# Gate and up matmuls of an expert tile taken one after the other, each with its own count

## The chip, the cores and the metric

The kernel runs on one core of one Trainium2 chip. The metric is the device time of one execution in microseconds (us), lower is better. The kernel before took 2155.87 us, the median of three runs (2154.51 to 2159.94).

## The reference

The whole is one layer on 4096 token rows of 512 numbers: an adapted projection, then a mixture of experts with a shared feed-forward part, and the input added at the end. What matters here is the mixture:

```python
scores = jax.nn.softmax(x @ gate_w.T, axis=-1)
topk_w, topk_idx = jax.lax.top_k(scores, TOP_K)          # 6 of 64 experts
...
buf = jnp.zeros((E, C, D), x.dtype).at[se, pos_c].add(jnp.where(valid[:, None], x[st], jnp.zeros((), x.dtype)))
g = jnp.einsum('ecd,efd->ecf', buf, w_gate)               # 352 columns
u = jnp.einsum('ecd,efd->ecf', buf, w_up)                 # 352 columns
eo = jnp.einsum('ecf,edf->ecd', jax.nn.silu(g) * u, w_down)
gathered = eo[se, pos_c] * (sw * valid.astype(sw.dtype))[:, None]
y = jnp.zeros_like(x).at[st].add(gathered).reshape(B, S, D)
```

## The kernel before

The program has two parts. The first (up to about 603 us) computes the projection, the routing and the shared feed-forward part and writes a table of tiles. The second, which the change touches, works through 223 tiles. A tile is up to 128 token rows of one expert; an expert has between one and a few tiles, and the 64 experts follow one another. Each engine has a loop of its own over the tiles, and the loops meet only at semaphores, which count tiles.

Every product of two float32 matrices is made of three matmuls (`split_mm`, L107 to L111): each factor is split into a high part and a low part, and high times high, high times low and low times high are added up in one accumulator. An accumulator is a bank of PSUM: `g_ps` for gate, `u_ps` for up, `xt_ps` and `ht_ps` for transposes, `o_ps` for the down product.

For tile g the engines do this:

- TensorE (`expert`, L1111) takes `gate_up(g)`, `transpose_rows(g+1)`, `down(g-1)` and `transpose_h(g)`, in this order. `gate_up` (L1094) waits for `xgh_ready` and `xgl_ready`, the two parts of the tile's rows, and issues 24 matmuls: for each of four chunks k of the 512 inputs three into `g_ps` and then three into `u_ps`. The last of the 24 counts up `gu_done`. `transpose_rows` (L1078) waits for the gathered rows `xg` and makes 4 transposes into `xt_ps`. `down` (L1084) waits for `hh_ready` and `hl_ready` of the tile before and makes 9 matmuls into `o_ps`. `transpose_h` (L1105) waits for `hm_ready` and makes 3 transposes into `ht_ps`.
- ScalarE (`slot`, L997) waits for `gu_done`, takes the silu of `g_ps` into `gs` (L999), copies `xt_ps` into the high part `xgh` of the next tile's rows (L982), waits for `th_done` and copies `ht_ps` into `hh` (L1004, L1005), and then splits chunks of the weights of a coming expert (L995, 512 chunks in all).
- VectorE (`slot`, L1046) waits for `silu_done`, multiplies `gs` by `u_ps` into `hm` (L1048), forms the low part `xgl` of the next rows (L1023), scales the result of `down(g-1)` into `eo` (`weigh`, L1027 to L1038, which waits for `d_done` and for the write of an earlier tile, `added`), forms `hl` (L1055, L1056) and the low parts of the weights (L1043).
- GpSimd (L961 to L965) gathers the rows of a later tile into the one buffer `xg` (L921), after `tx_done` has said that the buffer was read, and adds the rows `eo` of a finished tile to the output in DRAM (L948).
- SyncE loads the weights of the experts (L105), once `wl_ready` says that the place is free.

Each engine takes its instructions in the order written; no planner is involved.

Of the kernel before, what the change touches and what calls it, by code (L numbers as in the profile page):

```python
# [7 lines left out]
KD = D // P  # L8
E, TOPK = 64, 6
F = 352  # L10
# [29 lines left out]
def moe_kernel(nc, xT, xn, WT, AT, BT, scal, idx, gwT, cst, pad, shw, wE, out):  # L40
# [12 lines left out]
    with top:  # L53
# [3 lines left out]
        def ps(ctx, name, shape=(P, 512), dt=f32):  # L57
            return ctx.enter_context(nc.psum_tensor(name, list(shape), dt))

        def sem(name):  # L60
            return top.enter_context(nc.semaphore(name))
# [45 lines left out]
        def split_mm(out_, lh, ll, rh, rl, first, last):  # L107

            nc.tensor.matmul(out_, lh, rh, start=first, stop=False)  # L109
            nc.tensor.matmul(out_, lh, rl, start=False, stop=False)  # L110
            return nc.tensor.matmul(out_, ll, rh, start=False, stop=last)  # L111


        with ExitStack() as ctx:
# [5 lines left out]
            o = 4 * FS  # L120
# [4 lines left out]
            o = WROW + NCOL  # L125
# [733 lines left out]
        with ExitStack() as ctx:  # L859
# [6 lines left out]
            tail = sb(ctx, "tail", [P, 1])  # L866
            g_ps, u_ps, xt_ps, ht_ps, o_ps = (ps(ctx, n) for n in ("g_ps", "u_ps", "xt_ps", "ht_ps", "o_ps"))
            tx_done = sem("tx_done")
            xgh_ready, xgl_ready, gu_done, silu_done = sem("xgh_ready"), sem("xgl_ready"), sem("gu_done"), sem("silu_done")
            hm_ready, th_done, hh_ready, hl_ready = sem("hm_ready"), sem("th_done"), sem("hh_ready"), sem("hl_ready")  # L870
            d_done, eo_ready, idxd_ready = sem("d_done"), sem("eo_ready"), sem("idxd_ready")
            eo_zeroed = sem("eo_zeroed")
# [3 lines left out]
            def field(eng, g, f, lo, hi):  # L876
                return eng.value_load(tab[0:1, bass.ds(g * NF + f, 1)], min_val=lo, max_val=hi)  # L877

            def tiles(eng):
                return eng.value_load(tot[0:1, 0:1], min_val=E, max_val=E * CT)  # L880

            def last_tile(eng):
                return eng.value_load(tot[0:1, 1:2], min_val=E - 3, max_val=E * CT - 3) + 2

            with nc.Block() as block:
# [90 lines left out]
                @block.scalar  # L976
                def _(act):
                    total = tiles(act)

                    def rows_hi(g):  # L980
                        act.wait_ge(tx_done, g + 1)
                        act.copy(xgh[:], xt_ps[:]).then_inc(xgh_ready, 1)  # L982

                    rows_hi(0)

                    def split_weights(g, word, fresh):

                        qb = act.snap(word & 1023)
                        act.wait_ge(w_loaded, ((qb >> (NCH.bit_length() - 1)) + 1) * (16 * NLD))
                        if not fresh:  # L990


                            act.wait_ge(d_done, (word >> 20) + g)
                        with act.Fori(qb, (word >> 10) & 1023) as q:
                            act.copy(wh16[:, q % (2 * NCH), :], raw16[:, q % (2 * NCH), :]).then_inc(wh_ready, 1)  # L995

                    def slot(g, last=False):  # L997
                        act.wait_ge(gu_done, g + 1)
                        act.activation(gs[:], g_ps[:, 0:F], ACT.Silu).then_inc(silu_done, 1)  # L999
                        if not last:  # L1000
                            rows_hi(g + 1)
                            word = field(act, g + 1, T_WORD, 0, (1 << 21) - 1)
                        act.wait_ge(th_done, g + 1)
                        act.copy(hh[:, 0:2 * P], ht_ps[:, 0:2 * P])  # L1004
                        act.copy(hh[0:96, 2 * P:3 * P], ht_ps[0:96, 2 * P:3 * P]).then_inc(hh_ready, 1)  # L1005
                        if not last:

                            split_weights(g + 1, word, False)

                    split_weights(0, field(act, 0, T_WORD, 0, (1 << 21) - 1), True)  # L1010
                    slot(0)
                    with act.Fori(1, total - 1) as g:
                        slot(g)
                    slot(last_tile(act), True)

                @block.vector
                def _(dve):
                    total = tiles(dve)
                    dve.sem_inc(d_done, 1)

                    def rows_lo(g):
                        dve.wait_ge(xgh_ready, g + 1)
                        dve.tensor_tensor(xgl[:], xt_ps[:], xgh[:], ALU.subtract).then_inc(xgl_ready, 1)  # L1023

                    rows_lo(0)

                    def weigh(g, reused=True):  # L1027
                        col = field(dve, g, T_COL, 0, (1 << 18) - 1) & 511
                        dve.wait_ge(d_done, g + 2)
                        if not reused:  # L1030
                            dve.wait_ge(added[0], 16)
                            dve.wait_ge(added[1], 16)
                        else:

                            dve.wait_ge(added[0], 16 * (g >> 1) + 16)
                            dve.wait_ge(added[1], 16 * ((g - 1) >> 1) + 16)
                        dve.tensor_scalar(eo[:, bass.ds((g & 1) * D, D)], o_ps[:], wT[:, bass.ds(col, 1)], None,  # L1037
                                          ALU.mult).then_inc(eo_ready, 1)  # L1038

                    def split_weights(word):  # L1040
                        with dve.Fori(word & 1023, (word >> 10) & 1023) as q:
                            dve.wait_ge(wh_ready, q + 1)
                            dve.tensor_tensor(wl16[:, q % (2 * NCH), :], raw16[:, q % (2 * NCH), :], wh16[:, q % (2 * NCH), :],  # L1043
                                              ALU.subtract).then_inc(wl_ready, 1)

                    def slot(g, first=False, reused=True, last=False):  # L1046
                        dve.wait_ge(silu_done, g + 1)
                        dve.tensor_tensor(hm[:], gs[:], u_ps[:, 0:F], ALU.mult).then_inc(hm_ready, 1)  # L1048
                        if not last:
                            rows_lo(g + 1)  # L1050
                            word = field(dve, g + 1, T_WORD, 0, (1 << 21) - 1)
                        if not first:
                            weigh(g - 1, reused)
                        dve.wait_ge(hh_ready, g + 1)
                        dve.tensor_tensor(hl[:, 0:2 * P], ht_ps[:, 0:2 * P], hh[:, 0:2 * P], ALU.subtract)  # L1055
                        dve.tensor_tensor(hl[0:96, 2 * P:3 * P], ht_ps[0:96, 2 * P:3 * P], hh[0:96, 2 * P:3 * P],  # L1056
                                          ALU.subtract).then_inc(hl_ready, 1)
                        if not last:
                            split_weights(word)

                    dve.memset(eo[:], 0.0).then_inc(eo_zeroed, 1)
                    split_weights(field(dve, 0, T_WORD, 0, (1 << 21) - 1))
                    slot(0, first=True)
                    slot(1, reused=False)
                    slot(2, reused=False)
                    with dve.Fori(3, total - 1) as g:
                        slot(g)
                    last = last_tile(dve)
                    slot(last, last=True)
                    weigh(last)  # L1070

                    dve.memset(tail[:], 0.0).then_inc(eo_ready, 1)

                @block.tensor
                def _(pe):
# [18 lines left out]
                    def gate_up(g, par):  # L1094

                        pe.wait_ge(xgh_ready, g + 1)
                        pe.wait_ge(xgl_ready, g + 1)
                        for k in range(KD):
                            for o, dst in ((0, g_ps), (F, u_ps)):
                                a = par * WROW + GU0 + k * 2 * F + o  # L1100
                                last = split_mm(dst[:, 0:F], xgh[:, k * P:(k + 1) * P], xgl[:, k * P:(k + 1) * P],
                                                wh[:, a:a + F], wl[:, a:a + F], k == 0, k == KD - 1)
                        last.then_inc(gu_done, 1)

                    def transpose_h(g):  # L1105
                        pe.wait_ge(hm_ready, g + 1)
# [83 lines left out]
```

## Time and profile before

| what | us |
|---|---|
| median of three runs | 2155.87 |
| lowest and highest run | 2154.51, 2159.94 |
| the profiled execution's own time | 2153.87 |
| its span, first to last instruction | 2152.1 |
| TensorE busy in it | 2100.2 |
| VectorE busy | 1181.2 |
| GpSimd busy | 894.6 |
| ScalarE busy | 819.7 |

The profile is one execution on the chip. A row of a timeline gives the start, the duration, the engine, the line and what is written from what; in brackets stands the idle time of the engine before it and what ended that. PE is TensorE, PEld its weight loads, DVE VectorE, ACT ScalarE, POOL GpSimd. Matmuls are pipelined and their ends are modelled, so that the record of one matmul (0.32 us) runs into the next; the step from start to start is what one costs.

### The profile page before, as it was taken

How to read it: one execution, taken by the hardware profiler on the slowest of the kernel's cores; microseconds unless marked ns; L12 is line 12 of the kernel's file. 1: busy time of each engine (PE TensorE's matmuls, PEld its weight loads, DVE VectorE, ACT ScalarE, POOL GpSimd, SP SyncE). 2: the span in 40 equal slices, each digit the busy share in tenths (PEclk: the TensorE clock that was granted, in tenths of full speed). 3: DMA queues.
4: the chain of work that ended last, by engine and by line, in shares of the span. 5: the costliest groups of instructions: out<-in, count | busy, mean ns of one | idle time of the engine just before them, and what ended most of it. 6: DMA issues, size and time to landing. Idle time of an engine off the chain costs nothing.

```text
span 2152.1 us, 49650 instructions
## 1 busy us (share of the span) xinstructions
PE 2100.2 (98%) x11667; PEld 1858.5 (86%) x11668; DVE 1181.2 (55%) x2338; ACT 819.7 (38%) x1712; POOL 894.6 (42%) x1131
## 2 busy tenths in 40 slices
PE   8999999999979999999999999999999999999996
PEld 7787777777769999999999999999999999999996
DVE  6888522223335555556555555556555556555653
ACT  4443211112224344444444443444444444444442
POOL 2777760000024444444444444444444444444444
PEclk9999999999989999999999999999999999999998
DMA  5444221111357676777777666777677777777764
GB/s 191 158 148 149 65 84 58 58 58 58 102 156 179 153 179 161 168 172 180 178 172 171 161 161 160 167 171 182 163 170 186 180 172 172 172 173 174 182 140 73
DMA packets 123112, 320.53 MB, mean 149 GB/s; under 512 B 20562, under 2 KB 29522, under 8 KB 121875
## 3 DMA queue, kind: packets, MB, share of 16 engines
q1 hardware_dynamic: 66402, 201.80, 29.6%
q0 software_dynamic: 56688, 118.46, 29.5%
q8 instruction: 11, 0.18, 0.0%
q14 instruction: 11, 0.08, 0.0%
HBM read 234.54 MB, written 86.18 MB: 149 GB/s over the span
## 4 chain that ended last, share of the span: by engine, by line
PE 66%; DMA 4%; issue 1%; POOLq 0%; POOL 0%; DVE 0%; DVEq 0%; ACT 0%
PE o_ps L109 7%; PE o_ps L111 7%; PE o_ps L110 7%; PE g_ps L109 7%; PE u_ps L111 6%; PE g_ps L111 6%; PE g_ps L110 6%; PE u_ps L110 6%; PE u_ps L109 6%; PE xt_ps L1081 4%; PE ht_ps L1108 3%; DMA out_dram<-eo,idxd 2%; DMA xg<-H_rows,idxc 2%; POOLq L877 0%; DVE xgl L1023 0%
## 5 line engine op out<-in xcount | busy, mean ns | idle before, releaser
L948 POOL DMA_INDIRECT out_dram<-eo,idxd x224 | 365.2, 1630 | 283.9 <-DVE eo L1037 193.3
L921 POOL DMA_INDIRECT xg<-H_rows,idxc x224 | 226.0, 1009 | 486.8 <-PE xt_ps L1081 248.9
L1037 DVE TENSOR_SCALAR eo<-o_ps,wT 128x512 f32 (+1 forms) x223 | 167.5, 751 | 403.3 <-DMA out_dram<-eo,idxd 238.9
L1043 DVE TENSOR_TENSOR wl<-w_raw,wh x512 | 343.4, 714 | 5.4 <-ACT wh L995 5.3
L109 PE MATMUL g_ps<-wh,xgh 128*128 128x352 f32 x892 | 306.9, 344 | 2.4 <-DVE xgl L1023 1.8
L995 ACT CAST wh<-w_raw x512 | 302.7, 645 | 8.5 <-DMA w_raw<-wE_dram 6.4
L109 PE MATMUL o_ps<-wh,hh 128*128 128x512 f32 (+1 forms) x669 | 285.8, 427 | 11.7 <-DVE hl L1056 11.7
L111 PE MATMUL g_ps<-wh,xgl 128*128 128x352 f32 x892 | 288.6, 323 | 0.0
L111 PE MATMUL u_ps<-wh,xgl 128*128 128x352 f32 x892 | 288.3, 323 | 0.0
L110 PE MATMUL u_ps<-wl,xgh 128*128 128x352 f32 x892 | 288.2, 323 | 0.0
L110 PE MATMUL g_ps<-wl,xgh 128*128 128x352 f32 x892 | 288.1, 323 | 0.0
L109 PE MATMUL u_ps<-wh,xgh 128*128 128x352 f32 x892 | 287.2, 322 | 0.0
L999 ACT ACTIVATE gs<-g_ps 128x352 f32<-128x352 f32 x223 | 103.4, 464 | 439.2 <-PE u_ps L111 439.2
L111 PE MATMUL o_ps<-wh,hl 128*128 128x512 f32 (+1 forms) x669 | 265.1, 396 | 0.0
L110 PE MATMUL o_ps<-wl,hh 128*128 128x512 f32 (+1 forms) x669 | 264.6, 396 | 0.0
L1004 ACT CAST hh<-ht_ps 128x256 fp32r<-128x256 f32 x223 | 83.0, 372 | 423.0 <-PE ht_ps L1108 423.0
L1048 DVE TENSOR_TENSOR hm<-gs,u_ps 128x352 f32<-128x352 f32 x223 | 116.1, 520 | 232.0 <-ACT gs L999 231.2
L389 POOL DMA_INDIRECT slot_token<-pair_now,scI_now x192 | 204.7, 1066 | 68.3 <-issue 54.4
L109 PEld LDWEIGHTS g_ps<-wh,xgh 128*128 128x128 f32 x892 | 167.9, 188 | 8.2 <-issue 7.0
L110 PEld LDWEIGHTS g_ps<-wl,xgh 128*128 128x128 f32 x892 | 168.7, 189 | 0.0
L109 PEld LDWEIGHTS u_ps<-wh,xgh 128*128 128x128 f32 x892 | 168.0, 188 | 0.0
L111 PEld LDWEIGHTS g_ps<-wh,xgl 128*128 128x128 f32 x892 | 167.9, 188 | 0.0
(209 smaller groups left out, 3694.2 us busy)
## 6 DMA issues: line engine op xcount, KB each, us to landing
w_raw<-wE_dram SPq DMA_DIRECT2D x256, 544.0 KB
xraw<-xT_dram SPq DMA_DIRECT2D x16, 512.0 KB, 5.1
H_rows<-H_s SPq DMA_DIRECT2D x16, 512.0 KB
H_cols<-HT_s SPq DMA_DIRECT2D x16, 512.0 KB
wt_raw<-H_cols SPq DMA_DIRECT2D x8, 1024.0 KB, 5.2
xraw<-xn_dram SPq DMA_DIRECT2D x32, 256.0 KB, 2.7
out_dram<-xraw SPq DMA_DIRECT2D x32, 256.0 KB, 2.0
w_raw<-shw_dram SPq DMA_DIRECT2D x8, 544.0 KB, 5.2
```

Of the source, the lines that this page charges most:

```text
L109: nc.tensor.matmul(out_, lh, rh, start=first, stop=False)
L110: nc.tensor.matmul(out_, lh, rl, start=False, stop=False)
L111: return nc.tensor.matmul(out_, ll, rh, start=False, stop=last)
L389: pool.indirect_dma_start(out=slot_d, out_offset=bass.IndirectOffsetOnAxis(ap=scI_now[par][:, n:n + 1], axis=0), in_=pair_now[par][:, i, k ...
L921: pool.indirect_dma_start(out=xg[:], out_offset=None, in_=H_d, in_offset=bass.IndirectOffsetOnAxis(ap=idxc[par][:], axis=0)).then_inc(xg_l ...
L948: pool.indirect_dma_start(out=out, out_offset=bass.IndirectOffsetOnAxis(ap=idxd[par][:], axis=0), in_=eo[:, par * D:(par + 1) * D], in_off ...
L995: act.copy(wh16[:, q % (2 * NCH), :], raw16[:, q % (2 * NCH), :]).then_inc(wh_ready, 1)
L999: act.activation(gs[:], g_ps[:, 0:F], ACT.Silu).then_inc(silu_done, 1)
L1037: dve.tensor_scalar(eo[:, bass.ds((g & 1) * D, D)], o_ps[:], wT[:, bass.ds(col, 1)], None, ALU.mult).then_inc(eo_ready, 1)
L1043: dve.tensor_tensor(wl16[:, q % (2 * NCH), :], raw16[:, q % (2 * NCH), :], wh16[:, q % (2 * NCH), :], ALU.subtract).then_inc(wl_ready, 1)
L1048: dve.tensor_tensor(hm[:], gs[:], u_ps[:, 0:F], ALU.mult).then_inc(hm_ready, 1)
L1081: last = nc.tensor.transpose(xt_ps[:, k * P:(k + 1) * P], xg[:, k * P:(k + 1) * P], ident[:])
```

## The change

`gate_up` no longer alternates between the two accumulators in each chunk. It makes all twelve matmuls into `g_ps`, the last of which counts up `gate_done`, and then all twelve into `u_ps`, the last of which counts up `up_done`. `gu_done` is gone. ScalarE's silu waits for `gate_done`. VectorE's product waits for `silu_done` as before and for `up_done` beside it. The number of matmuls, their operands and the order of the three inside a `split_mm` are as they were.

```diff
-            xgh_ready, xgl_ready, gu_done, silu_done = sem("xgh_ready"), sem("xgl_ready"), sem("gu_done"), sem("silu_done")
+            xgh_ready, xgl_ready, silu_done = sem("xgh_ready"), sem("xgl_ready"), sem("silu_done")
+            gate_done, up_done = sem("gate_done"), sem("up_done")
@@ scalar @@
                     def slot(g, last=False):
-                        act.wait_ge(gu_done, g + 1)
+                        act.wait_ge(gate_done, g + 1)
                         act.activation(gs[:], g_ps[:, 0:F], ACT.Silu).then_inc(silu_done, 1)
@@ vector @@
                         dve.wait_ge(silu_done, g + 1)
+                        dve.wait_ge(up_done, g + 1)
                         dve.tensor_tensor(hm[:], gs[:], u_ps[:, 0:F], ALU.mult).then_inc(hm_ready, 1)
@@ tensor @@
                         pe.wait_ge(xgh_ready, g + 1)
                         pe.wait_ge(xgl_ready, g + 1)
-                        for k in range(KD):
-                            for o, dst in ((0, g_ps), (F, u_ps)):
+                        for o, dst, done in ((0, g_ps, gate_done), (F, u_ps, up_done)):
+                            for k in range(KD):
                                 a = par * WROW + GU0 + k * 2 * F + o
                                 last = split_mm(dst[:, 0:F], xgh[:, k * P:(k + 1) * P], xgl[:, k * P:(k + 1) * P],
                                                 wh[:, a:a + F], wl[:, a:a + F], k == 0, k == KD - 1)
-                        last.then_inc(gu_done, 1)
+                            last.then_inc(done, 1)
```

## Rows read from the trace of the kernel before

**Rows 1.** Stretches: us, busy time per engine (x instructions), granted clock, DMA share, GB/s.

```profile
640.00:2128.00 1488.00, 1482.83 (x8765) 1367.35 (x8764) 862.62 (x1600) 639.27 (x1380) 659.83 (x876) 1.00 0.70 168
```

**Rows 2.** Waits of TensorE, whole span: us in total, times, longest us.

```profile
PE o_ps L109 <- DVE hl L1056: 11.7, 3, 8.4
...
PE xt_ps L1081 <- DMA xg<-H_rows,idxc: 3.8, 7, 0.8
...
PE ht_ps L1108 <- DVE hm L1048: 0.7, 1, 0.7
...
PEld xt_ps L1081 <- DMA xg<-H_rows,idxc: 8.3, 17, 1.1
...
PEld ht_ps L1108 <- DVE hm L1048: 1.2, 2, 0.9
```

**Rows 3.** Timeline of one tile, 2117.9 to 2124.7 us.

```profile
2117.92 0.41 PE L109 MATMUL g_ps<-wh,xgh 128*128 128x352 f32 x1
2118.17 0.32 PE L110 MATMUL g_ps<-wl,xgh 128*128 128x352 f32 x1
...
2118.74 1.74 ACT L995 CAST wh<-w_raw  x3
...
2118.98 0.32 PE L109 MATMUL g_ps<-wh,xgh 128*128 128x352 f32 x1
...
2121.70 0.32 PE L111 MATMUL u_ps<-wh,xgl 128*128 128x352 f32 x1
2121.86 0.60 PE L1081 MATMUL xt_ps<-ident,xg 128*128 128x128 f32 x4
2122.06 0.46 ACT L999 ACTIVATE gs<-g_ps 128x352 f32<-128x352 f32 x1 [1.57 <-PE u_ps L111]
2122.21 0.48 PE L109 MATMUL o_ps<-wh,hh 128*128 128x512 f32 x1
2122.49 0.59 ACT L982 CAST xgh<-xt_ps 128x512 fp32r<-128x512 f32 x1
2122.53 0.39 PE L110 MATMUL o_ps<-wl,hh 128*128 128x512 f32 x1
2122.55 0.52 DVE L1048 TENSOR_TENSOR hm<-gs,u_ps 128x352 f32<-128x352 f32 x1 [0.79 <-ACT gs L999]
...
2123.11 0.69 DVE L1023 TENSOR_TENSOR xgl<-xt_ps,xgh 128x512 fp32r<-128x512 f32 x1
...
2124.17 0.39 PE L111 MATMUL o_ps<-wh,hl 96*128 96x512 f32 x1
2124.40 0.49 PE L1108 MATMUL ht_ps<-ident,hm 128*128 128x128 f32 x3
2124.65 0.41 PE L109 MATMUL g_ps<-wh,xgh 128*128 128x352 f32 x1
```

**Rows 4.** The silu over the whole span, by tile: count, min/median/max ns.

```profile
L999 ACT ACTIVATE gs<-g_ps x223: 463/464/466, 611.6 to 2128.8; 128x352 f32<-128x352 f32 x112
```

**Rows 5.** Timeline of the first tile, 611 to 614 us.

```profile
611.20 0.33 PE L111 MATMUL u_ps<-wh,xgl 128*128 128x352 f32 x1
611.36 0.60 PE L1081 MATMUL xt_ps<-ident,xg 128*128 128x128 f32 x4
...
612.63 0.55 PE L1108 MATMUL ht_ps<-ident,hm 128*128 128x128 f32 x3 [0.67 <-DVE hm L1048]
613.46 0.40 PE L109 MATMUL g_ps<-wh,xgh 128*128 128x352 f32 x1 [0.27 <-DVE xgl L1023]
...
612.00 0.59 ACT L982 CAST xgh<-xt_ps 128x512 fp32r<-128x512 f32 x1
...
612.62 0.69 DVE L1023 TENSOR_TENSOR xgl<-xt_ps,xgh 128x512 fp32r<-128x512 f32 x1
```

**Rows 6.** Timeline of the third tile and of the last: who ends the long waits.

```profile
633.15 0.77 PE L109 MATMUL o_ps<-wh,hh 128*128 128x512 f32 x1 [8.45 <-DVE hl L1056]
...
631.73 0.75 DVE L1037 TENSOR_SCALAR eo<-o_ps,wT 128x512 f32<-128x512 f32 x1 [12.40 <-DMA out_dram<-eo,idxd]
...
2132.94 0.75 DVE L1037 TENSOR_SCALAR eo<-o_ps,wT 128x512 f32 x1 [3.14 <-DMA out_dram<-eo,idxd]
...
2134.36 0.47 PE L109 MATMUL o_ps<-wh,hh 128*128 128x512 f32 x1 [2.74 <-DVE hl L1056]
```

## Prediction, made before the changed kernel ran

> **What bounds the kernel now.** I read the page's busy times first, then the stretches, then the waits of TensorE, and last the timeline of single tiles. The stretch from 640 to 2128 us holds 8765 matmuls, at 40 a tile some 219 of the 223 tiles, and in it TensorE is busy for 1482.83 of 1488 us at a granted clock of 1.00, its 2.4 GHz level [rows 1]. A busy share can hide waits, since the ends of matmuls are modelled, so the waits were read next. TensorE's own waits for VectorE's product `hm` come to 0.7 us over the whole span, and those of its weight loads to 1.2 us, in one and two places [rows 2]. The product, and the silu ahead of it, are therefore early in practically every tile. The larger waits are others: 11.7 us for `hl` in three places, and 3.8 and 8.3 us for gathered rows in 7 and 17 [rows 2].
>
> One tile shows why [rows 3]. From its first gate matmul (2117.92) to that of the next tile (2124.65) it takes 6.73 us, and TensorE fills them: 3.94 us for the 24 gate and up matmuls, 0.35 for the transposes of rows, 2.19 for the nine down matmuls, 0.25 for the transposes of `hm`. The silu starts at 2122.06, which is 0.36 us after the last up matmul has started, `hm` starts at 2122.55 and ends at 2123.07. TensorE asks for it at 2124.40. So `hm` has 1.33 us to spare, and the chain that the change shortens does not set the tile's length. TensorE's own steps do.
>
> **What the change does, part by part.**
>
> *The silu moves ahead.* The twelfth matmul, now the last gate one, starts at about 2117.92 + 0.25 + 10 x 0.16 = 2119.77. With the same 0.36 us behind it, the silu could start at 2120.13. ScalarE is then still in its three weight casts, until 2118.74 + 1.74 = 2120.48 [rows 3]. The silu runs from 2120.5 to 2120.96, by its 464 ns [rows 4], beside the up matmuls, which go on to 2121.86.
>
> *The product.* It starts 0.36 us after the last up matmul, at 2122.06, and ends at 2122.58: 0.49 us earlier than before. This is the whole of what is won, in each of 223 tiles. It adds to a reserve of 1.33 us, making it 1.82, and shortens nothing.
>
> *The rows of the next tile.* `xgh` follows the silu on ScalarE, and one could hope that it comes 0.46 us sooner. It does not: the four transposes that it copies end at 2121.86 + 0.60 = 2122.46, and it starts at 2122.49 already [rows 3]. The silu and the transposes happen to end together. With `xgh` where it was, `xgl` is where it was (2123.11), done at 2123.80, 0.85 us ahead of the next gate matmul. `eo`, `hl`, the weight splits, the gathers and the writes to the output wait for `xt_ps`, `ht_ps`, `o_ps` or a DMA, none of which moves. SyncE waits for the split weights, and GpSimd for the transposes and for `eo`, so their queues keep their times too.
>
> *The first tile* has no down matmuls between the up matmuls and the transposes of `hm`, and there TensorE does wait 0.67 us for the product [rows 5]. The product will be ready about 0.5 us sooner. But the next gate matmul then waits for `xgl`, already last by 0.27 us, whose chain is `xt_ps` (ends 611.96), `xgh` (612.00), `xgl` (612.62 to 613.31). That does not move, so the 0.5 us appear again as a longer wait at 613.46. The gain is 0. In the third tile TensorE waits 8.45 us for `hl`, behind an `eo` that a DMA holds for 12.40; at the end 2.74 us for the same reason [rows 6]. Silu and product are in neither chain.
>
> *The order of the matmuls.* The number, operands and sizes are the same. What changes is how often TensorE turns from one accumulator to the other: 7 times in a tile, then once. The steps are read off rows 3. Gate and up: from 2118.17 to 2121.70 there are 22 steps, 0.1605 us each, with 7 turns among them. Down: from 2122.53 to 2124.17 there are 7 steps, 0.2343 us each, with no turn. Per column that is 0.456 ns with turns and 0.458 without. Scaled to 352 columns a down step is 0.1611 us, so a turn would cost (0.1605 - 0.1611) x 22 / 7 = -2 ns. The starts are given to 10 ns, which leaves some 4.5 ns to each side, so a turn costs between -6.4 and +2.6 ns. Six turns fewer in 223 tiles are then between +8.6 and -3.5 us. I take 0, as the difference of the two steps is less than what the rows can resolve, and keep both ends.
>
> *A count more on TensorE.* The trace has counts on the last down matmul, which starts at 2124.17; the next instruction starts at 2124.40, a step of 0.23 us against 0.2343 without a count [rows 3]. I take 0, with 10 ns as the most: 2.2 us over 223 tiles. A gain is excluded, as nothing is taken away. The Trainium skill ("TensorE: Matmul & The Clock Gate", section "The cost: per-tile semaphore tail") has counts of many small matmuls follow one another at 26.3 ns each. By that the one added count would be an estimated 5.9 us over 223 tiles, if it stood in TensorE's way at all.
>
> *A wait more on VectorE.* Behind it on the engine stand `hm`, `xgl`, `eo` and `hl`. The nearest row is the wait for the silu, which passes 0.03 us after the silu's end (2122.52 to 2122.55) [rows 3]. It can cost between 0 and about twice that, in a place with 1.82 us to spare for `hm`, and about 0.5 us between `hm`'s new end and `xgl`'s start. I take 0. Were that cover gone, each 0.1 us would cost 22 us.
>
> *The silu beside the up matmuls.* ScalarE and VectorE already read PSUM beside the first gate matmuls (the copies into `hh`, the scaling into `eo`). The first five steps there take 0.81 us, 0.162 each, the 17 after them 2.72 us, 0.160 each [rows 3]. A silu spans three steps: 6 ns a tile, 1.3 us in all at most. It leaves its place beside the transposes, which may return as much. I take 0, between -1.3 and +1.3.
>
> **The sum** is 0 on the profiled span of 2152.1 us. With the 1.8 us outside the span the execution took 2153.9, and the median of the runs lies 2.0 us above that. The forecast is made against the median: 2155.9, rounded to 2156 us.
>
> **The rivals.**
>
> *A, the silu comes off the tile.* If TensorE did wait for the product in each tile, the 0.49 us would be won 223 times: 109 us, 2047 us. For it speaks only that `hm` waited for the silu. Against it are the 1.9 us at most of all waits for `hm` and the reserve of 1.33 us. Chance 0.01.
>
> *B, the gathers fall better.* TensorE loses 12.1 us in 24 waits for rows [rows 2]. Slight shifts might save two thirds of it: 8 us, 2148. Nothing in the change moves the gathers on purpose. Chance 0.03.
>
> *C, slower: a run of twelve into one accumulator.* Each matmul has to follow one into the same bank, and the step grows as in the nine down matmuls. At the upper end it costs 38 ns a tile, 8.6 us, 2164.5. It decides from 29 ns a tile on (6.5 us by 223). For it: 0.458 against 0.456 ns a column. Against it: the steps at a turn and between turns look the same, 0.16. Chance 0.05.
>
> *D, the added count holds TensorE.* By the bound of the rows it is +2.2 us, 2158. Chance 0.05. With the estimate from the skill's page it would be 2162; the step of 0.23 us behind a counting matmul does not bear it out.
>
> *E, the change does not do what it says.* ScalarE is late with its casts in every tile and the silu starts no earlier. The casts here end 1.4 us ahead of the last up matmul's end, which speaks against it. The time is that of the forecast, 2156. Chance 0.02.
>
> **How the numbers follow.** The forecast has 0.84. A difference of under 0.3%, 6.5 us, can't be told from none with this kernel. No change within that: 0.84 + 0.05 (D) + 0.02 (E) = 0.91. Faster: A and B, 0.04. Slower: C, 0.05. The range for 8 in 10 is the forecast's own, with the upper bounds of the count and of one accumulator in part: from 2156 - 6 = 2150 (3.5 for the turns, 2.5 for the measurement, whose runs lie 1.4 below and 4.1 above their median) to 2156 + 6 = 2162.
>
> **What would show it right or wrong.** In the profile after, the silu is ended by a gate matmul (`g_ps` L111) and no longer by an up one; `hm` starts about 0.36 us after the last up matmul and some 0.5 us ahead of `xgl`; a tile still takes 6.73 us and its 22 steps 0.16 each; the waits of TensorE for `hm` in the first tile shrink and those for `xgl` there grow by as much; waits for rows stay near 12 us. A tile of 6.70 us or less, or of 6.76 or more, would break the forecast; so would `xgh` starting well ahead of the end of the transposes' records, since then `xgl` and what follows it could move.

## The result, and the profile after

The changed kernel took 2152.98 us, the median of 20 runs (2149.18 to 2155.46). The kernel before took 2155.68 in 20 runs beside it (2151.46 to 2162.67). The ratio is 0.9984, with a 95% interval from 0.9976 to 0.9992: 3.4 us faster, between 1.7 and 5.2 (the two medians alone lie 2.7 apart). The forecast was 2156 and no change. The time lies in the range, which is 12 us wide, and the difference is under the 0.3% named there, but the twenty runs tell it from none. Something was won that the prediction had put at zero.

The page of the changed kernel, its span and first part (busy us, share of the span, instructions), reads:

```profile
span 2149.7 us, 49873 instructions
...
PE 2096.5 (98%) x11667; PEld 1856.8 (86%) x11668; DVE 1180.0 (55%) x2338; ACT 818.0 (38%) x1712; POOL 892.3 (42%) x1131
```

The number of matmuls is as before. The instructions are 223 more than the 49650 of the page before, one for each tile: the second wait of the product. The semaphore instructions in VectorE's own records rise from 117 to 340, which are these 223. The Trainium skill ("Perfetto Trace Analysis", section "Identifying Dependency Chains") says that such a further wait can be an instruction of its own put ahead of the waiting one, and the count agrees.

The waits of the changed kernel (us in total, times, longest us), beside [rows 2]:

```profile
PE o_ps L109 <- DVE hl L1058: 11.3, 3, 8.3
...
PE xt_ps L1083 <- DMA xg<-H_rows,idxc: 6.8, 11, 1.5
...
PE ht_ps L1110 <- DVE hm L1050: 1.2, 2, 0.9
...
PEld xt_ps L1083 <- DMA xg<-H_rows,idxc: 13.5, 24, 1.8
...
PEld g_ps L109 <- issue: 3.1, 4, 1.9
...
ACT gs L1000 <- PE g_ps L111: 37.4, 152, 2.5
DVE hm L1050 <- PE u_ps L111: 148.4, 169, 3.6
```

The last two rows show that the change does what it says: the silu is ended by a gate matmul, and the product by the last up matmul. The row `PEld g_ps <- issue` is the one that matters. In the kernel before it reads as follows, and the prediction had passed it over:

```profile
PEld g_ps L109 <- issue: 7.0, 24, 1.9
```

There, 24 times, the first weight load of a tile's gate matmuls waited for nothing that the profile shows. After, 4 times. Of the 24, 21 lie at the turns of TensorE's loop over pairs of experts (`pe.Fori(1, E // 2)`, L1131, 31 turns), at 718, 765, 819, 1002 us and so on; the gaps at nine more turns are shorter (0.13 to 0.15 us) and are left out of this view. The longest, of 1.9 us, is the start of the second part. Of the 4 left after the change one lies at a turn. One of them in the kernel before, with the waits of the tile around it (timeline, as in [rows 3]):

```profile
715.14 0.60 PE L1081 MATMUL xt_ps<-ident,xg 128*128 128x128 f32 x4
...
715.84 0.52 DVE L1048 TENSOR_TENSOR hm<-gs,u_ps 128x352 f32<-128x352 f32 x1 [1.44 <-ACT gs L999]
716.40 0.69 DVE L1023 TENSOR_TENSOR xgl<-xt_ps,xgh 128x512 fp32r<-128x512 f32 x1
...
717.69 0.49 PE L1108 MATMUL ht_ps<-ident,hm 128*128 128x128 f32 x3
718.10 0.19 PEld L109 LDWEIGHTS g_ps<-wh,xgh 128*128 128x128 f32 x1 [0.18 <-issue]
718.13 0.40 PE L109 MATMUL g_ps<-wh,xgh 128*128 128x352 f32 x1
```

And the same tile in the changed kernel:

```profile
714.83 0.60 PE L1083 MATMUL xt_ps<-ident,xg 128*128 128x128 f32 x4
...
715.10 0.52 DVE L1050 TENSOR_TENSOR hm<-gs,u_ps 128x352 f32<-128x352 f32 x1 [0.83 <-PE u_ps L111]
715.47 0.59 ACT L983 CAST xgh<-xt_ps 128x512 fp32r<-128x512 f32 x1 [1.90 <-PE xt_ps L1083]
716.09 0.69 DVE L1024 TENSOR_TENSOR xgl<-xt_ps,xgh 128x512 fp32r<-128x512 f32 x1 [0.46 <-ACT xgh L983]
...
717.37 0.49 PE L1110 MATMUL ht_ps<-ident,hm 128*128 128x128 f32 x3
717.62 0.41 PE L109 MATMUL g_ps<-wh,xgh 128*128 128x352 f32 x1
```

Before, from the transposes of `hm` (717.69) to the first gate matmul (718.13) there are 0.44 us, where an ordinary tile has 0.25 [rows 3]. After there are 0.25. A step that is longer than this 0.25 is called a late start below, and the branch back to the head of the loop a jump.

Of the 31 turns in the profile before, 29 have a late start of 0.40 to 0.46 us, 0.18 us too long on average, 5.3 us in all. The first turn (670.5) has the ordinary 0.25. One turn (1622.2) has 0.97: there VectorE was still at weight splits, behind an `eo` that a DMA had held, and `hm` came some 0.5 us later than elsewhere. In the changed kernel this one turn still has a late start, of 0.76 us (1620.6). The other 30 turns have 0.25.

### The profile page after: what moved, and what is told of

The parts are those of the page before. It is cut to its first block, busy times and chain, and to the rows that moved or that the text cites. A ratio compares the mean times of both kernels' runs of the same rounds, so it can differ in the third digit from the quotient of the medians.

```text
span 2149.7 us, 49873 instructions
## 1 busy us (share of the span) xinstructions
PE 2096.5 (98%) x11667; PEld 1856.8 (86%) x11668; DVE 1180.0 (55%) x2338; ACT 818.0 (38%) x1712; POOL 892.3 (42%) x1131
## 4 chain that ended last, share of the span: by engine, by line
PE 63%; DMA 6%; issue 2%; POOLq 0%; POOL 0%; DVE 0%; DVEq 0%; ACT 0%; SPq 0%; ACTq 0%
PE o_ps L109 7%; PE o_ps L111 7%; PE o_ps L110 6%; PE g_ps L109 6%; PE g_ps L111 6%; PE g_ps L110 6%; PE u_ps L109 6%; PE u_ps L110 6%; PE u_ps L111 6%; PE xt_ps L1083 4%; DMA xg<-H_rows,idxc 4%; PE ht_ps L1110 3%; DMA out_dram<-eo,idxd 1%; DMA w_raw<-wE_dram 1%; POOLq L878 0%
## 5 line engine op out<-in xcount | busy, mean ns | idle before, releaser
L983 ACT CAST xgh<-xt_ps 128x512 fp32r<-128x512 f32 x223 | 130.7, 586 | 424.9 <-PE xt_ps L1083 424.9
L1024 DVE TENSOR_TENSOR xgl<-xt_ps,xgh 128x512 fp32r<-128x512 f32 x223 | 154.1, 691 | 103.2 <-ACT xgh L983 102.5
L111 PEld LDWEIGHTS u_ps<-wh,xgl 128*128 128x128 f32 x892 | 168.1, 189 | 0.0
```

## The experiments

**Theory 1.** TensorE's sequencer stands at the wait for `hm`. (The sequencer is the part of the engine that takes the instructions in order and hands the matmuls over.) Behind that wait, at the end of a pair of experts, it has the transposes, the jump, a register load (`g0`, L1132) and the waits for weights and rows to get through before it can hand over the next gate matmul. That takes a fixed time from the moment `hm` is ready. Before, `hm` ended at 716.36 and the gate matmul started at 718.13: 1.77 us. In an ordinary tile the matmuls already handed over last longer than this way from `hm` to the next tile. With `hm` 0.43 us earlier they do at the jump as well. **Theory 2.** What helps is something else in the new stream: fewer turns between accumulators, or where the instructions lie.

The trace of the kernel before shows the way itself, in the records of TensorE's sequencer (PEldq), which a timeline leaves out. At the jump above, where `hm` ends at 716.36 (line, operation, count, duration in ns, start):

```profile
L1122 PEldq ALU_OP  x1: 36/36/36, 716.4 to 716.4; - x1
...
L1131 PEldq COMPARE_BRANCH  x1: 214/214/214, 716.7 to 716.7; - x1
...
L1132 PEldq TENSOR_LOAD <-bnd x1: 301/301/301, 717.2 to 717.2; - x1
...
L1132 PEldq SEQ_ASSERT  x1: 18/18/18, 717.8 to 717.8; - x1
...
L1097 PEldq EVENT_SEMAPHORE  x1: 51/51/51, 718.0 to 718.0; - x1
```

L1122 is the loop over an expert's tiles, L1131 the jump, L1132 the register load, L1097 the wait for the rows' low part. In all 223 tiles of this profile the sequencer's first record behind the wait for `hm` starts 54 to 57 ns after the product's end, so it is this wait that holds it. From the product's end to the start of the record of L1097 it takes 1.62 to 1.67 us at 30 turns and 0.77 us (median) in the tiles without a turn. The first turn takes 1.38 us: it enters the loop without the branch back, and it is the turn that is on time.

**1. The order alone.** The changed kernel with the silu held back to the end of the up matmuls:

```diff
-                        act.wait_ge(gate_done, g + 1)
+                        act.wait_ge(up_done, g + 1)
```

> The changed order of the matmuls and both counts stay, but ScalarE's silu waits for up_done, so hm comes as late as in the kernel before. TensorE's instructions are those of the changed kernel. Theory 1 (TensorE's sequencer passes the wait for hm 0.49 us earlier, and so is through with the jump to the next pair of experts in time): the 30 or so late starts of a tile's first gate matmul, 0.44 us after the start of the transposes of hm's last record instead of 0.25, come back, and the time is that of the kernel before, ratio 0.999 to 1.001. Theory 2 (the stretch of a run into one accumulator, or where the instructions lie, made the difference): the late starts stay away, ratio about 0.998.

Measured: ratio 1.000 (0.9988 to 1.0012), 30 late starts of 0.40 to 0.46 us. With exactly the changed TensorE stream the gain is gone. Theory 2 falls.

**2. An early `hm` in the old order.** The kernel before, with the product made from a constant, so that its output lacks the silu factor:

```diff
-                        dve.wait_ge(silu_done, g + 1)
-                        dve.tensor_tensor(hm[:], gs[:], u_ps[:, 0:F], ALU.mult)...
+                        dve.wait_ge(gu_done, g + 1)
+                        dve.tensor_tensor(hm[:], wT[:, 0:F], u_ps[:, 0:F], ALU.mult)...
```

> The kernel before in its old order with one edit: hm is made from u_ps and a constant tile as soon as gu_done is up, and no longer waits for the silu (its output lacks the silu factor; the silu itself still runs where it ran). hm is ready some 0.49 us earlier, as in the changed kernel. Theory 1: the late starts at the jumps vanish, 30 x 0.19 = 5.7 us less on TensorE, ratio about 0.998, as in the changed kernel. Theory 2: nothing changes, ratio 1.000, and 30 late starts of 0.44 us remain.

Measured: ratio 0.9980 (0.9969 to 0.9991), no late start left at a jump but the one with the late `hm` (1622.4, 0.66 us). An early `hm` alone is enough for the whole gain. The intervals of the times in experiments 1 and 2 overlap a little, from 0.9988 to 0.9991; the late starts, 30 against 1, leave no doubt. The tile shown above, in this kernel:

```profile
715.25 0.52 DVE L1048 TENSOR_TENSOR hm<-wT,u_ps 128x352 f32<-128x352 f32 x1 [0.96 <-PE u_ps L111]
...
717.59 0.49 PE L1108 MATMUL ht_ps<-ident,hm 128*128 128x128 f32 x3
...
717.84 0.41 PE L109 MATMUL g_ps<-wh,xgh 128*128 128x352 f32 x1
```

From the end of `hm` (715.77) to the gate matmul there are 2.07 us, more than the way needs, and the step from 717.59 is the ordinary 0.25.

**3. A late `hm` in the changed kernel.**

```diff
                         dve.wait_ge(up_done, g + 1)
+                        dve.tensor_tensor(spare[:], wT[:, 0:F], wT[:, 0:F], ALU.mult)
                         dve.tensor_tensor(hm[:], gs[:], u_ps[:, 0:F], ALU.mult).then_inc(hm_ready, 1)
```

> The changed kernel with one VectorE instruction more ahead of hm (a product of 128x352 from SBUF into a spare tile, some 0.4 us), after both waits. hm is about as late as in the kernel before, with the silu early. xgl should not move, or by under 0.1 us. Theory 1: the late starts at the jumps come back in part or whole, time as before the change, ratio 0.999 to 1.001. Theory 2: they stay away, ratio 0.998.

Measured: ratio 1.0006 (0.9993 to 1.0019), and late starts of 0.41 to 0.48 us at 29 jumps. The same tile:

```profile
710.86 0.51 DVE L1052 TENSOR_TENSOR hm<-gs,u_ps 128x352 f32<-128x352 f32 x1
711.40 0.69 DVE L1025 TENSOR_TENSOR xgl<-xt_ps,xgh 128x512 fp32r<-128x512 f32 x1
...
713.12 0.19 PEld L109 LDWEIGHTS g_ps<-wh,xgh 128*128 128x128 f32 x1 [0.20 <-issue]
713.15 0.40 PE L109 MATMUL g_ps<-wh,xgh 128*128 128x352 f32 x1
```

`hm` ends at 711.37 and the matmul starts at 713.15, 1.78 us later. One more instruction of VectorE takes the gain away again, though `hm` is still 1.3 us ahead of the transposes that use it. `xgl` is no part of this: in the tile shown it starts 1.28 or 1.29 us ahead of these transposes in all three kernels (before, changed, late `hm`).

**4. Half as many jumps.** The kernel before with four experts to a turn:

```diff
-                    with pe.Fori(1, E // 2) as i:
-                        g0 = pe.value_load(bnd[0:1, bass.ds(2 * i - 1, 1)], ...)
-                        expert(2 * i + 1, 1, expert(2 * i, 0, g0))
+                    with pe.Fori(1, E // 4) as i:
+                        g0 = pe.value_load(bnd[0:1, bass.ds(4 * i - 1, 1)], ...)
+                        for n in range(4):
+                            g0 = expert(4 * i + n, n % 2, g0)
```

(the first four experts stand ahead of the loop, written out)

> The kernel before with TensorE's loop over experts unrolled to four experts a turn instead of two, nothing else. If the late starts belong to the jump of this loop (Theory 1 in its part on the jump), there are half as many, 15, and TensorE gains 15 x 0.19 = 2.9 us, ratio 0.9985 to 0.999. If they belong to the change of an expert or to the weights, their number stays at 30 and the ratio at 1.000.

Measured: ratio 0.9988 (0.9976 to 1.0001), late starts of 0.40 to 0.46 us at 14 of the 15 turns, all but the first. The waits of its gate weight loads fell as they should, from 24 to 11:

```profile
PEld g_ps L109 <- issue: 4.2, 11, 1.9
```

The late starts belong to this loop's turn, and not to the change of an expert, which takes place 63 times in both kernels. By time alone the run would not settle it, since its interval touches 1.

**5. A second register load at the head of the turn**, in the kernel before and in the changed one:

```diff
                         g0 = pe.value_load(bnd[0:1, bass.ds(2 * i - 1, 1)], min_val=1, max_val=E * CT)
+                        pe.value_load(bnd[0:1, bass.ds(2 * i - 1, 1)], min_val=1, max_val=E * CT)
                         expert(2 * i + 1, 1, expert(2 * i, 0, g0))
```

> The kernel before with the register load at the head of TensorE's loop over pairs of experts (bnd, L1132) made twice. It asks what the 1.76 us between hm and the first gate matmul at a jump consist of. If the sequencer's work behind the wait for hm sets them, each late start grows by what one such load costs, at least 0.05 us, 30 times: 1.5 us or more, ratio 1.0005 to 1.003, and hm to gate grows from 1.76 us by as much. If the matmuls or the rows set them, the late starts stay at 0.44 us and the ratio at 1.000.

Measured: ratio 1.0078 (1.0065 to 1.0091), some 17 us more. The same tile in the kernel before with the load:

```profile
716.78 0.52 DVE L1048 TENSOR_TENSOR hm<-gs,u_ps 128x352 f32<-128x352 f32 x1 [1.44 <-ACT gs L999]
...
718.63 0.49 PE L1108 MATMUL ht_ps<-ident,hm 128*128 128x128 f32 x3
719.69 0.19 PEld L109 LDWEIGHTS g_ps<-wh,xgh 128*128 128x128 f32 x1 [0.83 <-issue]
719.72 0.40 PE L109 MATMUL g_ps<-wh,xgh 128*128 128x352 f32 x1 [0.60 <-issue]
```

From `hm`'s end (717.30) there are now 2.42 us, and the step from the transposes is 1.09: one load costs 0.65 us, far more than the least that had been asked for, and the ratio lies above the 1.0005 to 1.003 expected. The record of the load itself has 0.30 us, and with what follows it up to the next instruction's record the way grew by 0.65 (1.66 to 2.31, medians). That gave a number to put to the changed kernel before its run.

> The changed kernel with the second register load at the head of TensorE's loop. Such a load took 0.65 us at each jump of the kernel before (late starts of 1.09 us instead of 0.44). In the changed kernel hm ends 2.00 us ahead of the next tile's first gate matmul where nothing is late. If the sequencer's work behind the wait for hm is a chain of 1.76 us, and with the load 1.76 + 0.65 = 2.41 us, the start is late by 2.41 - 2.00 = 0.41 us at 30 jumps: late starts of 0.66 us instead of 0.25, and 12 us more than the changed kernel, ratio to the kernel before 1.0035 to 1.005. If the load costs its 0.65 us at a jump whatever hm does, it is 20 us more than the changed kernel and the ratio 1.0075.

Measured: 2160.87 us, ratio 1.0020 (1.0009 to 1.0030), late starts of 0.61 to 0.68 us at 27 of the 31 turns, most at 0.66. The tile:

```profile
710.74 0.52 DVE L1050 TENSOR_TENSOR hm<-gs,u_ps 128x352 f32<-128x352 f32 x1 [1.03 <-PE u_ps L111]
...
713.02 0.49 PE L1110 MATMUL ht_ps<-ident,hm 128*128 128x128 f32 x3
713.66 0.19 PEld L109 LDWEIGHTS g_ps<-wh,xgh 128*128 128x128 f32 x1 [0.40 <-issue]
713.69 0.40 PE L109 MATMUL g_ps<-wh,xgh 128*128 128x352 f32 x1 [0.17 <-issue]
```

From `hm`'s end (711.26) there are 2.43 us, as in the kernel before with the load. The same load costs 0.65 us a jump there and 0.41 here, since the changed kernel, with 2.00 us from `hm`'s end, had 0.24 us more than the way of 1.76. The late start came out as forecast (0.66). The time did not: 8 us more than the changed kernel beside it (2152.79), where 12 were forecast and where the late starts of its trace add up to 12.8. The ratio, too, lies below the 1.0035 to 1.005 expected. Some 4 us were recovered elsewhere.

**6. The kernels again, for more profiles.**

> The kernel before once more, for a second profile. Its 30 late starts should be there again with 1.76 us from hm to gate. The start of the second part (the first transposes of rows, 603.34 us in the first profile) and the waits for gathered rows should differ from the first profile by some us, as nothing fixes them.

> The changed kernel once more, for a second profile. No late starts at the jumps. If the earlier start of the second part (599.71 against 603.34 us) belonged to the change, it is near 600 again; if it is chance, it may lie anywhere between 597 and 604.

> The changed kernel again, beside the next one on one chip. Ratio to the kernel before 0.997 to 0.999, no late starts at the jumps, and waits for gathered rows of some 10 to 14 us, more than the 6 to 10 us of the kernels with late starts, if the gathers give part of the gain back.

Measured: 2154.18 and 2157.82 us for the first two, one execution each. The changed one was the slower of this pair, so single executions say nothing here. The third had a median of 2152.79 and a ratio of 0.9986 (0.9974 to 0.9998), the gain again. The late starts are there in the profile of the kernel before (28, with 1.77 us from `hm`) and absent in both of the changed one, but for the turn with the late `hm` (0.92 and 0.73 us). The first transposes of rows stood at 603.34 and 601.87 us before, and 599.71, 601.64 and 603.09 after. Over all thirteen profiles they lie between 597.5 and 604.5, for an unchanged first part. The 3.6 us between the two profiles compared at first were chance, and larger than the effect.

The waits for gathered rows, weight loads alone (`PEld xt_ps <- DMA`), in us: with late starts 8.3 and 11.6 (kernel before), 12.1 (order alone), 10.8 (late `hm`), 11.0 (before, four experts), 12.0 and 9.2 (with the load), on average 10.7. Without them 13.5, 17.9 and 11.2 (changed kernel), 16.3 (early `hm`), 13.2 and 14.2 (changed, four experts), on average 14.4. So where TensorE is through sooner it waits longer for the rows, by 3.7 us on average, against the 5.3 won at the jumps. Counted by the starts of the matmuls the two groups lose 8.6 and 11.5 us there, 2.9 apart. Such a shift would also explain part of the missing 4 us of the load (9.2 us with it, 11.2 beside it). The two groups overlap a little and the intervals of the times (1.7 to 5.2 us won) don't fix the share. It is the likely account of where part of the gain went, but not a shown one. A second buffer for the rows would have tested it. It was not tried.

**7. Four experts to a turn in the changed kernel.**

> The changed kernel with TensorE's loop unrolled to four experts a turn. The changed kernel has no late starts at the jumps left, so Theory 1 expects nothing from fewer jumps: ratio to the kernel before about 0.998, as for the changed kernel. If the jump still cost something there, half of it would be won: 0.997 or less.

> The changed kernel with four experts a turn again. With no late starts left there is nothing for fewer jumps to win: the same time as the changed kernel beside it, within 0.1%. A time of 0.9973 of the kernel before or less again, with the changed kernel at 0.9984, would say that a jump costs something that the late starts don't show.

Measured: 0.9973 (0.9962 to 0.9984) and 0.9976 (0.9963 to 0.9988), against 0.9984 and 0.9986 of the changed kernel. The medians on the same chip are 2151.76 and 2152.79, 1.0 us apart. The intervals overlap widely, so this does not part the two kernels; it stays open whether a turn costs something that the late starts don't show. It is the fastest version run, and it is faster than the kernel before.

## Why the prediction was right and wrong

**The step that failed** is the one on the product: "It adds to a reserve of 1.33 us, making it 1.82, and shortens nothing." The reserve was counted up to the transposes that use `hm`. But the wait for `hm` holds the sequencer, and what stands behind it in TensorE's stream is late with it, as the sequencer's records show. The prediction named the queue behind the added wait on VectorE and did not ask what stands behind TensorE's existing one. Counted that way, at a turn of the pair loop there were 1.33 us up to the transposes and 0.25 from there to the gate matmul, 1.58 us, against a way of 1.76: short by 0.18 us. That is the measured loss, 29 times, 5.3 us. With `hm` 0.43 us earlier there are 2.00 us, and nothing is short. Of the 5.3 us, 3.4 (1.7 to 5.2) came off the time; where the rest went is the open end of experiment 6. The row that says it (`PEld g_ps <- issue: 7.0, 24`) was in the same view as [rows 2].

**The silu** moved as forecast, to where ScalarE has ended its casts. In the tile that answers to [rows 3] it starts at 2118.41, right behind them, and the product at 2120.14, which is 0.42 us after the last up matmul instead of 0.36. The product is thus 0.43 us earlier than before, not 0.49, and its reserve up to the transposes is 1.76 us, not 1.82:

```profile
2118.41 0.45 ACT L1000 ACTIVATE gs<-g_ps 128x352 f32<-128x352 f32 x1
...
2119.88 0.60 PE L1083 MATMUL xt_ps<-ident,xg 128*128 128x128 f32 x4
2120.14 0.52 DVE L1050 TENSOR_TENSOR hm<-gs,u_ps 128x352 f32<-128x352 f32 x1 [0.37 <-PE u_ps L111]
...
2120.51 0.59 ACT L983 CAST xgh<-xt_ps 128x512 fp32r<-128x512 f32 x1 [1.65 <-PE xt_ps L1083]
...
2121.13 0.69 DVE L1024 TENSOR_TENSOR xgl<-xt_ps,xgh 128x512 fp32r<-128x512 f32 x1 [0.46 <-ACT xgh L983]
...
2122.42 0.49 PE L1110 MATMUL ht_ps<-ident,hm 128*128 128x128 f32 x3
2122.66 0.41 PE L109 MATMUL g_ps<-wh,xgh 128*128 128x352 f32 x1
```

**The next rows** stayed: `xgh` starts 0.63 us after the transposes start, `xgl` 1.25 us, both as in [rows 3]. **The first tile** too came out as worked: the wait for `hm` fell from 0.67 to 0.25 us and that for `xgl` rose from 0.27 to 0.70, so nothing was won there.

**The order of the matmuls**: experiment 1 has the new order and count with the old timing and gives 1.0000 within 0.0012, so the two together cost or win at most 2.6 us. In the traces the step is 0.161 us at a turn between the accumulators and within a chunk of the kernel before, and 0.160 within a run of the changed one (medians). The matmul behind the added count starts 0.164 us after the one that counts in the changed kernel and 0.160 in experiment 1, so the count costs 4 ns at most in the median, under 1 us in all. The 26.3 ns a count of the Trainium skill ("TensorE: Matmul & The Clock Gate", section "The cost: per-tile semaphore tail") would be an estimated 5.9 us over the tiles; these steps exclude it for a count in this stream of long matmuls.

**The waits for rows** were read too high: the prediction added the waits of TensorE and of its weight loads, 12.1 us in 24 waits, but both rows tell of the same stalls. The weight loads' row has 8.3 us in 17, and by the starts of the matmuls TensorE lost 6.3 us there. Rival B was thus priced at 8 us where 4 to 5 would have been two thirds. In the profile after the waits did not fall but rose.

**The other rivals.** A, the silu off every tile, did not happen: a tile still takes 6.73 us. C, a dearer run into one accumulator, and D, the count, are bounded by experiment 1 and the steps above. E is ruled out by the waits.

## What to carry to other kernels

The wait for `hm` held not only the transposes that need it but TensorE's sequencer, and so everything behind it in the stream: branches, register loads, the next waits. Where traces look like this, the reserve of a buffer has to be counted to the first instruction that comes late behind the wait, and at the turn of a loop that is another, longer way than in its body (1.66 against 0.77 us here). Where an engine is busy for 1482.83 of 1488 us [rows 1], small rows named "issue" at a fixed place of a loop are among the first to read.

## What the runs showed of the hardware

- One load of a register from SBUF on TensorE's stream took 0.65 us (late starts of 1.09 against 0.44 us); its own record has 0.30. In the changed kernel, with 0.24 us to spare at the turn, the same load cost 0.41.
- TensorE's sequencer did not go past its wait for `hm`: in the kernel before its next record starts 54 to 57 ns after the product's end, in all 223 tiles. A branch back took 0.21 us in its record and 0.07 where it fell through at the end of the loop.
- The way from the end of VectorE's product to the next tile's first gate matmul took 1.76 us at the jumps with a late start (1.72 to 1.80, in four kernels), and 2.37 to 2.43, mostly 2.42, with one load more in two.
- The unchanged first part of the program ended up to 7 us apart in thirteen profiles, more than the effect studied. Here only the count of the late starts and many runs, not a pair of spans, could tell.
